# Outputs of each attention unit by halves, the last level of the inverse in both column halves of the array, and the first loads of the second stage during attention

**Trace summary.** One profiled execution on the slowest core, in us unless ns is written; L12 is line 12 of the kernel. 1 busy time (PEld: TensorE's weight loads), 2 busy tenths in 40 slices (PEclk: granted clock), 3 DMA queues, 4 the chain that ended last, 5 costly groups with the idle time before them and its releaser, 6 DMA issues. The chain is left out here.

```text
span 4343.4 us, 82221 instructions
## 1 busy us (share of the span) xinstructions
PE 4183.8 (96%) x30773; PEld 2600.4 (60%) x30773; DVE 3344.1 (77%) x8520; ACT 2305.1 (53%) x5251; POOL 449.0 (10%) x406
## 2 busy tenths in 40 slices
PE   7899999999999999999999999998699999999999
PEld 4566666666666666666666666666344444444444
DVE  5888887888887888887888878886355989898950
ACT  3555555555555555555555555554245656555533
POOL 0111111111111111111111111110000000000000
PEclk9999999999999999999999999999899999999999
DMA  2111111011111112111111111100202445444520
GB/s 74 41 38 38 31 42 33 31 37 38 33 40 33 33 35 72 41 37 33 38 33 35 42 33 31 38 30 11 91 1 94 163 140 174 151 153 151 172 76 10
DMA packets 202464, 263.47 MB, mean 61 GB/s; under 512 B 18222, under 2 KB 101426, under 8 KB 202066
## 3 DMA queue, kind: packets, MB, share of 16 engines
q1 hardware_dynamic: 202066, 258.20, 18.4%
HBM read 249.24 MB, written 8.91 MB: 59 GB/s over the span
## 5 line engine op out<-in xcount | busy, mean ns | idle before, releaser
L470 PE MATMUL bank<-xnT,w_qkv 128*128 128x512 f32 x2048 | 926.3, 595 | 4.9 <-ACT raw L744 4.2
L470 PEld LDWEIGHTS bank<-xnT,w_qkv 128*128 128x128 f32 x2048 | 373.6, 191 | 401.9 <-issue 383.2
L1053 DVE SCALAR_TENSOR_TENSOR conv<-raw,conv_w,conv 128x1024 f32<-128x1024 f32 x384 | 516.1, 1344 | 121.7 <-ACT conv L721 112.6
L583 PE MATMUL bank<-w_out_unit,oT 128*128 128x512 f32 x1024 | 505.7, 617 | 7.9 <-ACT oT L790 7.9
L544 PE MATMUL bank<-w_z_unit,xnT 128*128 128x256 f32 x2048 | 487.2, 381 | 0.0
L544 PEld LDWEIGHTS bank<-w_z_unit,xnT 128*128 128x128 f32 x2048 | 371.1, 191 | 40.4 <-issue 0.2
L1291 PE MATMUL bank<-xnT_f,w_gu 128*128 128x512 f32 x704 | 328.2, 610 | 9.1 <-ACT xnT_f L1783 8.2
L744 ACT COPY raw<-bank 128x512 f32<-128x512 f32 x256 | 149.7, 585 | 349.8 <-PE bank L470 346.7
L1309 PE MATMUL bank<-w_down,hidden 128*128 128x512 f32 x704 | 318.1, 595 | 2.8 <-DVE hidden L1331 2.8
L1299 PE MATMUL bank<-xnT_f,w_gu 128*128 128x512 f32 x704 | 316.9, 593 | 0.6 <-DVE hidden L1331 0.5
L838 ACT ACTIVATE squares<-o 128x128 f32<-128x128 f32 x512 | 153.9, 301 | 297.2 <-DVE o L1097 261.0
(11 more groups left out here) (240 smaller groups left out, 7697.1 us busy)
## 6 DMA issues: line engine op xcount, KB each, us to landing
rows_b<-bc_rows SPq DMA_DIRECT2D x256, 256.0 KB, 3.4
rows_c<-bc_rows SPq DMA_DIRECT2D x256, 256.0 KB, 3.5
w_qkv<-in_w_qkv SPq DMA_DIRECT2D x128, 256.0 KB, 2.9
decay<-gc_rows SPq DMA_DIRECT2D x64, 512.0 KB, 3.9
w_z_unit<-in_w_z SPq DMA_DIRECT2D x32, 512.0 KB, 4.5
w_out_unit<-in_w_out SPq DMA_DIRECT2D x32, 512.0 KB, 5.0
x_after<-x SPq DMA_DIRECT2D x16, 256.0 KB, 2.0
x_blocks<-x_after SPq DMA_DIRECT2D x4, 1024.0 KB, 12.3
```

What stands on the lines that cost most here:

```text
L470: made = e.matmul(PROJ[:, :], w_qkv[:, p % 2, j, :], xnT[:, n // HK, j, h * BANK:(h + 1) * BANK], start=j == 0, stop=j == KT - 1)
L583: made = e.matmul(OB[:, :], oT[:, r, :], w_out[:, N % 2, r, :], start=r == 0, stop=r == REP - 1)
L1053: e.scalar_tensor_tensor(acc, raw[:, i % 2, tap:tap + T], conv_w[:, tap, col:col + 1], acc, ALU.mult, ALU.add).then_inc(on["conv"], 1)
```

**Old kernel.**

- time, median of 3: 4351.08 us (4346.99 to 4353.99)
- the profiled execution: 4345.06 us, span 4343.4 us
- PE busy: 4183.8 us, 96% of the span
- DVE busy: 3344.1 us, 77%
- ACT busy: 2305.1 us, 53%
- POOL busy: 449.0 us, 10%
- mean granted clock of TensorE: 0.989 of full speed
- x_blocks load, issue to landing: 12.3 us median of four

**Task.**

```python
x = x + attn_a(layernorm(x))   # 16 key heads, 32 value heads of 128: gated delta rule
x = x + ffn(layernorm(x))      # FP4 weights, 512 -> 2 x 1408 -> 512, then an RMS norm
x = x + attn_b(layernorm(x))   # state-space scan, 16 states
x = x + ffn(layernorm(x))
# attn_a:
#   mixed = silu(causal_conv4(x @ w_qkv)); q, k normalised; z = x @ w_z
#   for each t: state *= exp(g_t); delta = (v_t - k_t state) * beta_t
#               state += k_t (x) delta; out_t = q_t state
#   core = norm_w * out * rsqrt(mean(out^2)) * silu(z);   result = core @ w_out
# ffn weights: _FP4_LUT[nibble] * scale, nibbles packed eight to an int32
```

**Patch.** The output work of a unit is done by halves of four chunks: norm, scale, gate and silu(z) of the first half in slots 20 to 22 and of the second in 24 to 26, and the output projection in slots 23 to 30. Attention has four slots fewer, and the ring of outputs holds eight chunks in place of twelve. In the last unit the outputs are transposed ahead of the projection, into banks that are free by then. In the last level of the inverse, products of odd index go to the other half of the array's columns and of the bank's partitions; ScalarE copies the even ones and VectorE the odd ones, and the second product comes behind the output projection. x_blocks, rows_b and the scales' tile are allocated for the whole program: the transposed x of attention lies in x_blocks, and once batch 0's part of it is free (slot 160), its rows for the second part, the FP4 words of gate and up, and the scales are loaded there. The second part unpacks its first piece after two normed tiles.

```diff
-INVERSE, SCAN, ZPROJ, WOUT = 13, 16, 17, 27
+INVERSE, SCAN, ZPROJ, WOUT = 13, 16, 17, 23
 LAST = WOUT + NC
+PREFETCH = PER_UNIT * (HK + 4)
 UNITS = B * HK
 ATTENTION_SLOTS = PER_UNIT * (UNITS - 1) + LAST
 GATES = (0, 9)
-O_RING = 12
+O_RING = 8
...
+        xnT = early["x"].rearrange("p q t d -> p (q t d)").rearrange("p (b k t) -> p b k t", b=B, k=KT)
...
+        squares = k_scaled
...
+        def turned_o(N, t):
+            return two(OB, 0) if N < UNITS - 1 else two((PROJ, MIX)[t % 2], 0)
+        def out_rows(N, t):
+            return OB if N < UNITS - 1 or t % 2 == 0 else INV
+        def turned_to(N, t):
+            return oT if N < UNITS - 1 or t % 2 == 0 else resid
+        def turned_in(N, t):
+            if N < UNITS - 1:
+                return (t,)
+            return {1: (1, 2), 2: (3,), 3: (), 4: (4, 5), 5: (6,), 6: (7,), 7: ()}.get(t, (t,))
...
+        lower_at = lambda i: (slice(hp, P), slice(0, hp))[i % 2]
+        upper_at = lambda i: (slice(0, hp), slice(hp, P))[i % 2]
...
+                if slot == PREFETCH:
+                    c["wait_folded"](e)
+                    e.wait_ge(on["z_pe"], 4 * HK)
+                    e.wait_ge(on["x_store"], 16 * NC)
+                    for q in range(NH):
+                        rows = x_out[0].rearrange("(q c p) d -> q p c d", p=P, q=NH)[q]
+                        e.dma_start(early["x"][:, q, :, :], rows).then_inc(early[f"x_early{q}"], 16)
+                    for i, name in enumerate(("gate_up_scales", "down_scales")):
+                        rows = dram[name].rearrange("g (n p) -> (g n) p", p=P)
+                        e.dma_start(early["scales"][0:rows.shape[0], i, :], rows).then_inc(early["scales_early"], 16)
+                    e.dma_start(early["words"], dram["gate_up_packed"].rearrange("(n p) w -> p n w", p=P)).then_inc(
+                        early["words_early"], 16)
...
-                        made = e.matmul(inv_ps[hp:P, i, :], lt[0:hp, i, hp:P], inv[0:hp, i, :],
+                        made = e.matmul(inv_ps[lower_at(i), i, :], lt[0:hp, i, hp:P], inv[0:hp, i, :],
                                         start=True, stop=True)
                     else:
-                        made = e.matmul(inv_ps[0:hp, i, :], off[hp:P, i, :], ttT[hp:P, i, hp:P],
...
+                    for ahead in turned_in(N, t):
+                        at = 8 * N + ahead
+                        if ahead % HALF == 0:
+                            e.wait_ge(on["gate"], 2 * N + ahead // HALF + 1)
+                        if N < UNITS - 1:
+                            if at > 0:
+                                e.wait_ge(on["x_add"], at)
+                        elif ahead >= 2:
+                            e.wait_ge(on["oT_copy"], at - 1)
+                        else:
+                            e.wait_ge(on["a_weight"], 4 * UNITS)
+                        for r in range(REP):
+                            made = e.transpose(turned_o(N, ahead)[:, r, :], o[:, at % O_RING, r, :], c["ident"][:, :])
+                        made.then_inc(on["oT_pe"], 1)
...
-                inverse_step(slot, 1)
+                inverse_step(slot, 1, (0, 1))
...
+                    if N == UNITS - 1:
+                        e.wait_ge(on["x_add"], 8 * N + max(t - 1, 0))
+                        if t == 1:
+                            e.wait_ge(on["invT"], 2 * UNITS)
+                            e.wait_ge(on["inv_dve"], INV_STEPS * 2 * UNITS)
                     for r in range(REP):
-                        made = e.matmul(OB[:, :], oT[:, r, :], w_out[:, N % 2, r, :],
+                        made = e.matmul(out_rows(N, t)[:, :], turned_to(N, t)[:, r, :], w_out[:, N % 2, r, :],
                                         start=r == 0, stop=r == REP - 1)
                     made.then_inc(on["wout_pe"], 1)
+                inverse_step(slot, 1, (2,))
...
+                n_z, a_z = unit_at_only(slot, 21), 0
+                if n_z is None:
+                    n_z, a_z = unit_at_only(slot, 25), 1
...
+                    z_half = z[:, HALF * a_z:HALF * (a_z + 1), :, :]
+                    e.activation(z_half, z_half, ACT.Silu).then_inc(on["z_silu"], 1)
...
-                        e.mul(off[hp:P, :, :], inv_ps[hp:P, :, :], -1.0).then_inc(on["inv_neg"], 1)
+                        e.mul(off[hp:P, 0::2, :], inv_ps[hp:P, 0::2, :], -1.0).then_inc(on["inv_neg"], 1)
...
+                    n = unit_at_only(slot, 20 + 4 * a)
+                    if n is not None:
+                        N = n
+                        e.wait_ge(on["o_square"], 2 * N + a + 1)
+                        square_sum = o_rstd[:, N % 2, HALF * a:HALF * (a + 1), :]
+                        e.activation(square_sum, square_sum, ACT.Ln, bias=c["eps"], scale=1.0 / DK ** 2).then_inc(
+                            on["rstd_ln"], 1)
+                        e.wait_ge(on["rstd_ln"], 2 * N + a + 1)
+                        e.activation(square_sum, square_sum, ACT.Exp, scale=-0.5).then_inc(on["rstd"], 1)
...
-                        e.copy(invT_i(a)[0:hp, :, hp:P], inv_ps[0:hp, :, :]).then_inc(on["invT"], 1)
+                        e.copy(invT_i(a)[0:hp, 0::2, hp:P], inv_ps[0:hp, 0::2, :]).then_inc(on["invT"], 1)
...
+                    n = unit_at_only(slot, INVERSE + 4 * a + 3)
+                    if n is not None:
+                        e.wait_ge(on["inv_pe"], 6 * (2 * n + a) + 6)
+                        e.tensor_copy(invT_i(a)[0:hp, 1::2, hp:P], inv_ps[hp:P, 1::2, :]).then_inc(on["inv_dve"], 1)
...
-                    n = unit_at_only(slot, 26 + a)
+                    n = unit_at_only(slot, 22 + 4 * a)
...
+                    n = unit_at_only(slot, INVERSE + 4 * a + 2)
+                    if n is not None:
+                        e.wait_ge(on["inv_pe"], 6 * (2 * n + a) + 5)
+                        e.tensor_scalar(off[hp:P, 1::2, :], inv_ps[0:hp, 1::2, :], -1.0, None, ALU.mult).then_inc(
+                            on["inv_dve"], 1)
...
+                    half = slice(HALF * a, HALF * (a + 1))
+                    n = unit_at_only(slot, 20 + 4 * a)
+                    if n is not None:
+                        N = n
+                        e.wait_ge(on["squares"], 8 * N + HALF * a + HALF)
+                        e.wait_ge(on["norm_exp"], 3 * N + 3)
+                        by = q_square[:, N % 3, half].unsqueeze(2).broadcast_to([P, HALF, REP])
+                        e.tensor_tensor(o_rstd[:, N % 2, half, :], o_rstd[:, N % 2, half, :], by, ALU.mult).then_inc(
+                            on["o_square"], 1)
+                    n = unit_at_only(slot, 21 + 4 * a)
+                    if n is not None:
+                        N = n
+                        e.wait_ge(on["rstd"], 2 * N + a + 1)
+                        by = q_factor[:, N % 3, half].unsqueeze(2).broadcast_to([P, HALF, REP])
+                        e.tensor_tensor(o_rstd[:, N % 2, half, :], o_rstd[:, N % 2, half, :], by, ALU.mult).then_inc(
+                            on["o_factor"], 1)
+                        e.wait_ge(on["o_factor"], 2 * N + a + 1)
+                        rows = o_half(N, a)
+                        by = o_rstd[:, N % 2, half, :].unsqueeze(3).broadcast_to([P, HALF, REP, P])
+                        e.tensor_tensor(rows, rows, by, ALU.mult).then_inc(on["o_scaled"], 1)
                 for a in range(2):
...
-            if layer == 0:
+            if layer == 0 and q < NH:
+                e.wait_ge(early[f"x_early{q}"], 16)
...
-            words_gu, words_down = hb("words_gu", [P, OT, D // NIB], I32), hb("words_down", [P, HT, INNER // NIB], I32)
-            rows16, rows32, scale = hb("rows16", [P, 2, P], F16), hb("rows32", [P, 2, P]), hb("scale", [P, 2, P])
+            words_gu, words_down = early["words"], hb("words_down", [P, HT, INNER // NIB], I32)
+            rows16, rows32, scale = early["scales"], hb("rows32", [P, 2, P]), hb("scale", [P, 2, P])
...
-                e.dma_start(x[:, 0, :, :], part(x_in, 0)).then_inc(on["x_in0"], 16)
-                e.dma_start(rows16[0:counts[0], 0, :], dram["gate_up_scales"].rearrange(
-                    "g (n p) -> (g n) p", p=P)).then_inc(on["scale_rows"], 16)
-                e.dma_start(rows16[0:counts[1], 1, :], dram["down_scales"].rearrange(
-                    "g (n p) -> (g n) p", p=P)).then_inc(on["scale_rows"], 16)
-                e.dma_start(words_gu[:, :, :], dram["gate_up_packed"].rearrange("(n p) w -> p n w", p=P)).then_inc(
-                    on["words"], 16)
...
-                    else:
-                        e.wait_ge(on["words"], 32)
+                    elif at == 0:
+                        e.wait_ge(early["words_early"], 16)
+                    if PIECES[k] == ("down", 0, 0):
+                        e.wait_ge(on["words"], 16)
                     if at == 0:
...
-                e.wait_ge(on["scale_rows"], 32)
+                e.wait_ge(early["scales_early"], 32)
                 for i in range(2):
```

(66 more changed lines are left out.)

26 lines of the change are left out of this document (12 added, 14 removed).

**Estimate beforehand.** The prediction took TensorE to bound steady attention; 50 us there, 23 us at attention's end and 12 us from the loads sum to 85 us, so 4351 - 85 = 4266 us, range 4232 to 4318 us.

**After the run.** New time over old: 0.985, so faster.

The changed kernel takes 4283.63 us (median of 4, 4280.43 to 4285.06) against 4349.03 us for the kernel before on the same chips: a ratio of 0.985 with a 95% interval of 0.9838 to 0.9863, 65.4 us less. The execution that was profiled took 4285.06 us, its span is 4283.4 us, 60.0 us less than the span before.

The account below looks back on a forecast made before the run.

Parts of the forecast that it names:

- steady attention is bound by TensorE: Steady attention: TensorE busy 1079.5 of 1080 us, VectorE with 201 us of slack, so matrix time removed counts in full.
- half of the level's time would go: Last level of the inverse: two column groups overlap matmuls, halving its 146 us and saving 73 us at best.
- The sum: The forecast's total gain of 85 us: 50 us in steady attention, 23 us at attention's end, 12 us from early loads.
- new waits for VectorE: Steady attention: TensorE waiting for VectorE takes back some of the 73 us, leaving 50 us.
- the strongest way to a slower kernel: Steady attention: VectorE falls behind, delaying each unit's scan 3.5 us, 112 us over 32 units; about 4375 us; slower: chance 0.04.
- the 0.8 us that had been estimated: Inverse's last level: VectorE's two new copies of 64 x 256 for each half unit, free unless TensorE waits for it.
- The end of attention: Attention's end: outputs transposed ahead remove most waits, and first-half projections cover the second half's gating, for 23 us.
- The loads: Start of the second part: scales, x and words are already there, removing waits including 9.7 us on scales; 12 us gained.

**Why the kernel became faster by 65 us, and which steps of the prediction held.**

**The main cause is the overlap of matmuls in two halves of the array's columns.** With the column halves alone undone the changed kernel took 4349.88 us, the time of the kernel before (ratio 1.0001, 0.9991 to 1.0011), so they carry 66 us in it; added alone to the kernel before they gave 47 us (4303.39 us). The two products of the inverse's last level took TensorE 146 us in all (2 x 73.0) and take 88 us (43.6 + 44.0), with the same number of instructions. The column halves bring a second thing, copies by ScalarE that are half as wide, with VectorE making the others. Of the 2.26 us by which a unit's period grew when both were undone, 1.84 us are the products themselves, from start to start, and 0.41 us are the wider copies, which the output projection then waits for.

**That steady attention is bound by TensorE, so that matrix time counts in full, was right as long as nothing new made TensorE wait.** Of the eight slots of a unit six kept their time to 0.01 us, and the two with the products became shorter. The period of a unit fell from 92.64 to 91.42 us.

**That half of the level's time would go, 73 us at best, was sized wrongly.** A product fell from 1.14 to 0.68 us, not to 0.57, and 58 us went. The trace shows why. Before, the second record of a product starts 107 ns after the first, each later one 58.4 ns after the one ahead of it, and the last one lasts 218 ns: 107 + 14 x 58.4 + 218 = 1143 ns. After, two records start 6 to 7 ns apart, the second pair starts 107 ns after the first, and each later pair 58.4 ns after the one ahead: 107 + 6 x 58.4 + 7 + 218 = 682 ns. So the rate doubles exactly, but the first step and the end of the last record are not shortened, and the estimate had halved them as well. The ends of matmuls are modelled in these records and only their starts are measured, but the starts confirm the size: from the first record of a product to the next matmul behind it, it took 1.07 us and takes 0.61 us, 0.46 us less, and with the column halves alone in the kernel before, the slot that holds two products (slot 3) became 0.92 us shorter, twice 0.46. The Trainium skill, page "TensorE: Matmul & The Clock Gate", section "Measured speedup vs the span model", gives three column tiles a speedup of 2.38, and a span of one matmul plus a few ns for each further tile. The trace agrees for one pair, with 6 ns between its starts; for the whole product of eight matmuls in two halves it shows a speedup of 1143 / 682 = 1.68.

**The sum took 50 us for steady attention, after new waits for VectorE; by the period it became 39 us (1.22 us x 32 units), and the wait was another one.** It was for ScalarE, and it came from a part of the change that the sum had given no price: the second product was moved behind the output projection. In one slot of each unit ScalarE has the inverse's copy ahead of the copy of the transposed outputs; the copy of the inverse waits for the first product, the copy of the outputs waits behind it though its input has been there for 2.8 us (from 1505.73 to 1508.52 us), and the product that used to cover both now stands behind the matmul that needs them. TensorE was idle for 0.43 us in each unit, and by the starts of its matmuls the order cost 0.81 us of the period. With the product put back ahead of the output projection the kernel took 4273.75 us, 10 us less; with the two copies exchanged instead it took 4270.08 us (ratio 0.9822 against 0.985). Without the column halves, and all else of the change kept, a unit took 1.04 us more than in the kernel before, 33 us in all, as much as the ends of the program gained: that is why this kernel came out at the time of the kernel before. That 39 us is not further from 50 us is partly luck: the shorter products alone are worth 59 us (4 x 0.46 us x 32), so waits took back 20 us where 23 us had been allowed, but for a wait that had not been named.

**VectorE, which was to be the strongest way to a slower kernel, did not hold the scan up by 3.5 us a unit, but it is the next bound.** In the changed kernel the periods show no wait for it in steady attention. As soon as the wait for ScalarE is gone, one slot of each unit is 0.34 to 0.46 us longer, since a scan matmul waits for VectorE's residual; that took back 0.34 of 0.69 us in the kernel with the product put back. Outside steady attention VectorE's new copies did hold TensorE up: 4.5 us once among the first units, at the second product, and 5.6 us in the last slots, where the scan waits for the copied inverse. Its two new copies took 0.42 and 0.43 us, the 0.8 us that had been estimated, and they run beside ScalarE's: both started at 1508.12 us on one bank and took 0.42 and 0.38 us, one on its lower 64 partitions and one on its upper. The Trainium skill, page "PSUM — Partial Sum Buffer", section "PSUM bank collisions raise a hardware error", says that two engines may be in one bank at once if they touch different quadrants of partitions, which this placement keeps to; no run here shows what happens otherwise.

**The end of attention was to give 23 us and gave about 24, in part by luck.** From the last matmul of the scan to the last output projection the kernel took 51.2 us before and 18.7 us after, 32.5 us less, more than was forecast, and two losses to which the prediction had given no price brought it down. At the start unit 4 came 4.9 us later (some 2.5 us of it can be this execution's), with 36 records of the output projection ahead of it in place of 20. Between the last projection of inputs and the last scan matmul it took 3.9 us more, with the same number of matmuls; TensorE was idle there for 25.8 us in place of 20.5 us, 5.6 us of it for VectorE's copy of the inverse. That copy is not shown to be the cause, as with the column halves undone this stretch is as long without it, and the cause of the 3.9 us stays open. Without the turns ahead of the last unit the kernel took 12.0 us more (4295.63 us); the rest is put down to the outputs by halves, which were not undone by themselves.

**The loads were to give 12 us and gave half of it.** From the last output projection to the first gate matmul it was 23.8 us and is 17.2 us. The first wait of the second part fell from 9.7 to 3.6 us and not to nothing: even with the data there, VectorE's first copy starts 2.5 us after its last addition. With the loads put back this stretch took 23.1 us, but the whole kernel only 2 to 4 us more, with overlapping intervals (4285.74 us, ratio 0.986 against 0.985), so their worth to the end is open between 2 and 6 us. That the lead in the traces falls from 64.0 to 59.9 us in the second part may be the clock: between the first and the last gate matmul the granted clock was at its lower level (1.2 GHz) for some 50 us in the trace after and 35 us in the one before. It was not tried by itself. In part it can be the execution: kernels with the same second part took 1197.2 to 1200.7 us between these two matmuls, and the kernel before 1196.6 us.

So the gain that was forecast, 85 us, was 20 us too large by the medians (65.4 us). The two traces differ by 60.0 us: 33.7 us of steady attention from unit 4 on, 23.7 us at the end of attention with what was paid for it, 6.6 us at the loads, less 4.1 us in the second part. Against the forecast 25 us are missing in the traces: 16 us in steady attention, 5 us at the loads and the 4 us that the second part took back. The steps that were wrong are the size of the overlap and which wait takes part of it back.

**What to carry to other kernels.**

Where an engine is the bound of a steady loop, small matmuls that use half of the array's columns can be given alternating halves, and the rate doubles; of a short burst count as halved only the steps from one start to the next, not the first step and not the end of its last matmul. When a piece of work is moved in one engine's program, look at what it covered in its old place, and at the order in which the other engines serve the two pieces around it: an in-order engine that waits for the later input first held back a copy that had been ready for 2.8 us. A gain that is large in busy time should be checked slot by slot, as the slot that gives half of what its twin gives names the new wait.

**What the runs showed of the hardware.**

- Two 64 x 64 float32 matmuls that read the same 64 partitions and write to different column halves run side by side: in the changed kernel the two records of a pair start 6 to 7 ns apart, and pair follows pair every 58.4 ns, against one record every 58.4 ns in one half. The first step is 107 ns in both. Their weight loads start 7 ns apart too (1507.385 and 1507.392 us).
- Slots in which TensorE does not wait for VectorE repeat to 0.01 us over 22 units, so that means of single slots resolve a tenth of a microsecond where a kernel's time varies by 1 to 10 us between executions. A slot that waits for VectorE's residual spreads by 0.03 us, and in two of the three kernels where it does, one unit stands out by 0.7 and 0.9 us.
- A wait of TensorE can show at the weight load instead of the matmul (in the kernel before with the column halves added, the scan's multiplication by the inverse has 23.3 us of it at its weight loads and 1.7 us idle at its matmuls), so both rows have to be read.
